# The experts' first rows prepared inside attention's last batch, and the shared expert moved to the front

## The chip, the cores and the metric

The kernel runs on one core of a Trainium2 chip. The metric is the device time of one execution in microseconds. Each engine (PE the matmul engine, DVE the vector engine, ACT the scalar engine, POOL, and SP, which here only issues DMAs) works through its own program in order; they meet through semaphores alone.

## The reference, cut to what matters

`x` has 8 batches of 256 rows of 256 numbers, 2048 rows in all. Two layers follow one another:

```python
x = x + xattn(layernorm(x), ctx, ...)      # 16 heads of 16, image keys and text keys, two softmaxes
x = x + ffn(layernorm(x), ...)

# ffn, for h = layernorm(x):
scores = softmax(h @ gate_weight.T); topk_w, topk_idx = top_k(scores, 6)       # 64 slots
flat = w_dense[:, inv_mapping]; scalar = flat.sum(-1); soft = softmax(where(flat == 0, -1e9, flat))
y = sum over 8 experts of scalar * expert(h, soft)                             # low-rank mixes, silu(gate) * up, down
sh = silu(h @ sh_gate_W.T) * (h @ sh_up_W.T) @ sh_down_W.T                     # shared expert, 352 wide
return y + sh
```

The context length of these inputs is short, so the kernel takes the branch `few_attention` (four tiles of keys).

## The kernel before, in words

`build` loads the weights and chooses with a branch on a register between `few_attention` and `everything` (the long path, with its code between the two), and then runs `ffn`. All inputs and outputs of matmuls that need more than single-pass accuracy are split: a value is cast to `fp32r` (the high part, `xhi`), and the low part (`xlo`) is the value minus the high part; a product takes three passes (high x high, high x low, low x high).

**Attention.** `few_attention` is a written-out schedule: time is counted in slots, 16 to a batch, and the table `WHEN` says in which slot of its batch each step is due. Every engine walks through the same slots in the same order and executes what is due for it, in the order in which its loop lists the steps. Batch 7's slots begin with 112. In a slot PE computes one pair of score tiles for the maxima (`maxima`, L965), DVE reduces it (L1274, L1275), and PE may overwrite it only then; PE computes a second pair seven slots later (`scores`, L951) and ACT takes its exponentials (L1107). Turned queries and keys go through two PSUM banks in turn (`T_BANKS`, `T_ORDER`); `take` waits until the bank's content of two uses ago has been copied. In slot 124 the output projection of batch 6 (`project_out`, L1071) and its addition to x (`output`, L1300) are due besides. The statistics of x for the second layernorm are gathered batch by batch (`second_stats`), and those of rows 0 to 1023 are finished in batch 3's last slots (`second_scale`). For the last batch no next batch's projections are due.

**Experts.** `ffn` begins as a new block when attention's last output has been added to x. Rows are treated in two halves `h` (1024 rows, 8 tiles of 128), each with two chunks of 512:

- `norm(h)` on DVE (four tiles, L1986) and ACT (four, L1850) writes normalised rows into `xn[h]` (the memory of `WB`); `transposes(h)` on PE (L1619) turns them; `rows(h)` on ACT (L1859) copies them to `xT[h]` (the memory of `sg` and `hh`); `high_half(h)` on DVE (L1995) casts to `xhi`; `low_half(h)` on POOL (L1548) subtracts to `xlo`.
- The shared expert's weights `SHW` are loaded by SP (L1497), cast on DVE to `SHhi` (L2134) and subtracted on POOL to `SHlo` (L1592).
- Routing: `logits_turned(h)` (L1628), `logits(h)` (L1634), on DVE `shifted(h)` (L2003, L2004), on ACT `logits_exp(h)` (L1867), on DVE `largest(h)` (top eight of eight tiles L2010, sum, replacement L2014, weights L2017, L2018), then `dense_turned`, `picked` (L1648), the second softmax, and the weights' trip through DRAM.
- Shared expert: twelve units `sh_gate_up(u)` of 12 matmuls each (L1668), three per chunk; ACT's `sh_silu(u)` (L1890), DVE's `sh_hidden(u)` (L2054), `sh_down(ch)` (L1683) and `sh_add(ch)` (L2061).
- Then 32 units (8 experts x 4 chunks) of the routed experts, L1693 to L1769 on PE.

The order of the opening is written out by hand on each engine. On PE it was:

```python
transposes(0)
logits_turned(0)
logits(0)
sh_gate_up(0)
sh_gate_up(1)
transposes(1)
sh_gate_up(2)
logits_turned(1)
sh_gate_up(3)
```

On DVE it was `norm(0)`, statistics of the last batch, constants, the cast to `SHhi`, `high_half(0)`, `shifted(0)`, `scale`, `norm(1)`, `sh_hidden(0)`, `largest(0)`, `sh_hidden(1)`, `high_half(1)`, `sh_hidden(2)`, `high_w1(0)`, `shifted(1)`, `sh_hidden(3)`, `largest(1)`, and so on.

Of the kernel before, what the change touches and what calls it, by code (L numbers as in the profile page):

```python
# [100 lines left out]
def attention(nc, g, NT, tag):  # L101
# [666 lines left out]
    div=(15, 19, 23, 26), att=(27,), wo=(28,), ln2=(32, 33))  # L768
WHEN_FIRST = dict(kv=(-22, -20, -18, -16), rms=(-15,), prime_q=(-14, -14), high_q=(-10,), prime_k=(-13, -13, -13, -13),
# [3 lines left out]
T_ORDER = ("qt2", "kt", "qt1", "xn", "q", "kv")  # L773
# [7 lines left out]
def due(slot, what):  # L781

    for b in range(B):
        for i, at in enumerate(WHEN_FIRST.get(what, WHEN[what]) if b == 0 else WHEN[what]):
            if slot == PERIOD * b + at:
                yield b, i


def few_attention(nc, g, sctx):

    bank, pair, x1, idf = g["bank"], g["pair"], g["x1"], g["idf"]
    NT, S, HP = NT_SHORT, NT_SHORT + 1, HEADS // 2
    kind = [0 if k < MIXED else 1 if k == MIXED else 2 for k in range(NT)]
    slots = [[k] if k < MIXED else [k, k + 1] if k == MIXED else [k + 1] for k in range(NT)]
    with ExitStack() as ctx:
# [5 lines left out]

        KT, QX1, QX2 = sb("KT", [P, HP, NT * P], F32R), sb("QX1", [P, HP, SQ], F32R), sb("QX2", [P, HP, SQ], F32R)
        Ktok = [sb(f"Ktok_{j}", [P, NT, HEADS, BLOCK]) for j in range(2)]
        Qtok = [sb(f"Qtok_{j}", [P, QT, HEADS, BLOCK]) for j in range(2)]
        Vx = [sb(f"Vx_{j}", [P, S, HEADS, HD + 1]) for j in range(3)]
        PT = sb("PT", [P, 8, 2, 2, SQ])
        ctxT = [sb(f"ctxT_{j}", [P, S, 2, P]) for j in range(2)]
        xn, xnT = sb("xn", [P, QT, D]), sb("xnT", [P, 2, SQ])
        q, kf = [sb(f"q_{j}", [P, QT, D]) for j in range(2)], [sb(f"kf_{j}", [P, NT, D]) for j in range(2)]
# [15 lines left out]
        t_full, t_free = [[sem(f"t_{n}{j}") for j in range(2)] for n in ("full", "free")]  # L825
        kb_done, acc, rms_seed, rms_done, plc = sem("kb_done"), sem("acc"), sem("rms_seed"), sem("rms_done"), sem("plc")
# [37 lines left out]
        with nc.Block() as block:  # L864
            @block.sync
            def _(sp):
# [17 lines left out]
                for j in range(2):  # L884
                    sp.wait_ge(ctx_in[j], 16 * (B // 2))

            @block.gpsimd
            def _(pool):
# [36 lines left out]

                for t in Ktok + Qtok:
                    pool.memset(t[:, :, :, 48:64], 0.0).then_inc(zeroed, 1)
                for slot in range(FIRST, LAST):
# [6 lines left out]
                    for b, i in due(slot, "high_k"):  # L935
                        if i == 0:
                            low_keys(b)
                            add_bias(b)

            @block.tensor  # L940
            def _(pe):
# [53 lines left out]
                def rows_turned(b):  # L995
# [7 lines left out]
                    ins.then_inc(filled("xn", b), 1)  # L1003

# [70 lines left out]
                for slot in range(FIRST, LAST):  # L1075
# [14 lines left out]
                    for b, k in due(slot, "kv"):  # L1090
                        project_keys(b, k)
                        if b == 0 and k == NT - 1:
                            bias_out()
                    for b, gr in due(slot, "pv"):
# [9 lines left out]
            def _(act):  # L1104
# [51 lines left out]
                for slot in range(FIRST, LAST):  # L1156
# [24 lines left out]
            def _(dve):  # L1181
# [119 lines left out]

                stats_of(0, range(QT))
                stats(0, 1)
                for slot in range(FIRST, LAST):
# [35 lines left out]
                    for b, i in due(slot, "ln2"):  # L1340
# [3 lines left out]
                        elif i == 1 and b == B // 2 - 1:  # L1344
                            second_scale(dve, c, g, 0)
# [25 lines left out]
T_BANK = ((4, 5, 6, 7), (4, 6, 7, 4))  # L1371
# [7 lines left out]

def ffn(nc, g, out):  # L1380
# [3 lines left out]
    with ExitStack() as ctx:  # L1384
        def sb(n, s, d=F32):
            return ctx.enter_context(nc.sbuf_tensor(n, s, d))

        def sem(n):
            return ctx.enter_context(nc.semaphore("f_" + n))

        xhi, xlo = sb("xhi", [P, 2, TOK], F32R), sb("xlo", [P, 2, TOK], F32R)
        sums = sb("sums", [P, NTOK, EXPERTS])
        W1, MU = sb("W1", [P, 2, W1C]), sb("MU", [P, 2, P])
        W1hi = [sb(f"W1hi_{j}", [P, 2, W1C], F32R) for j in range(2)]
        W1lo = [sb(f"W1lo_{j}", [P, 2, W1C], F32R) for j in range(2)]
        QB = [sb(f"QB_{j}", [P, 2 * P]) for j in range(2)]
        QS = [sb(f"QS_{j}", [P, 2 * P]) for j in range(2)]
        DW = [sb(f"DW_{j}", [P, 2, D]) for j in range(2)]
        DS = [sb(f"DS_{j}", [P, D]) for j in range(2)]
        DA = [sb(f"DA_{j}", [P, 2, E_ALL]) for j in range(2)]  # L1400
        WB = [sb(f"WB_{j}", [P, TOK]) for j in range(2)]
        WT = [sb(f"WT_{j}", [P, TOK], BF16) for j in range(2)]
        WM = [sb(f"WM_{j}", [P, W1C], BF16) for j in range(2)]
# [1040 lines left out]
```

## Time and profile before

| | |
|---|---|
| three runs | 943.37 us median (943.14 to 945.63) |
| profiled execution | 941.63 us; its span from first to last instruction 939.8 us |
| busy, share of the span | PE 861.3 us (92%), DVE 585.0 (62%), ACT 416.5 (44%), POOL 142.0 (15%) |
| mean granted clock of PE | 0.978 of full speed |
| DMA | 37.87 MB, 40 GB/s in the mean |

The profiled execution's time is 1.8 us more than its span, which is what lies before the first and behind the last instruction. Busy shares are means over the whole span. In the page's 40 slices (23.5 us each) PE is at 9 tenths nearly everywhere; it drops to 7 and 5 in the two slices from 399 to 446 us, where attention ends and the experts begin.

### The profile page before, as it was taken

What the parts mean: (1) busy time and instruction counts of PE and PEld (TensorE: products, weight loads), DVE (VectorE), ACT (ScalarE), POOL (GpSimd) and SP (SyncE); (2) the same over time, 40 slices, a digit from 0 to 9 for tenths busy, and PEclk for the clock granted to TensorE, in tenths of its full rate; (3) what the DMA queues carried; (4) which work ended last, traced back from release to release, by engine and by line L of the source; (5) the groups of instructions that cost most, each with busy time, mean ns of one, the idle gap of its engine ahead of it and who ended that gap; (6) DMA issues with size and microseconds to landing.
All of it is one profiled execution on the core that took longest, in us unless ns stands there. A gap on an engine that the chain in (4) does not pass through costs nothing.

```text
span 939.8 us, 14272 instructions
## 1 busy us (share of the span) xinstructions
PE 861.3 (92%) x5612; PEld 581.1 (62%) x5612; DVE 585.0 (62%) x1276; ACT 416.5 (44%) x705; POOL 142.0 (15%) x209
## 2 busy tenths in 40 slices
PE   3688999999999998875899999999999999999997
PEld 2344555555555555543577667777777777777776
DVE  2777676767677767742984366564657565656654
ACT  1446676767676767752361132222223222222321
POOL 1412121212121212000521011110202020111100
PEclk9899999999999999995999999999999999999999
DMA  5400100000000000002203400313122130403002
GB/s 160 135 29 1 29 1 29 1 29 1 29 1 1 2 1 1 2 1 81 62 6 86 116 29 17 74 45 74 45 55 63 27 92 1 101 17 74 1 15 75
DMA packets 20900, 37.87 MB, mean 40 GB/s; under 512 B 3964, under 2 KB 14844, under 8 KB 19804
## 3 DMA queue, kind: packets, MB, share of 16 engines
q1 hardware_dynamic: 20684, 35.85, 14.3%
q8 instruction: 46, 0.75, 0.4%
q10 hardware_dynamic: 144, 1.05, 0.3%
q14 instruction: 26, 0.21, 0.1%
HBM read 33.48 MB, written 3.41 MB: 39 GB/s over the span
## 4 chain that ended last, share of the span: by engine, by line
PE 46%; DVE 5%; ACT 1%; DMA 1%; issue 0%; SPq 0%; DVEq 0%
PE psum L1710 15%; PE psum L1769 11%; PE psum L1701 5%; PE psum L1749 3%; PE psum L1740 3%; PE psum L1742 3%; PE psum L1724 2%; PE psum L1683 2%; PE psum L1668 1%; PE psum L1693 1%; DVE xhi L1995 1%; DMA SHW<-in_sh_up_gateT 1%; DVE shh L2054 0%; DVE left L2014 0%; DVE top L2010 0%
## 5 line engine op out<-in xcount | busy, mean ns | idle before, releaser
L1107 ACT ACTIVATE s_PT<-psum 128x1024 f32<-128x1024 f32 x128 | 132.5, 1035 | 55.7 <-PE psum L951 54.2
L1274 DVE TENSOR_REDUCE s_mx<-psum 128x2 f32<-128x514 f32 x128 | 88.2, 689 | 55.0 <-PE psum L965 54.1
L2123 DVE SCALAR_TENSOR_TENSOR x<-psum,sums,x 128x256 f32<-128x256 f32 x128 | 56.0, 479 | 69.7 <-PE psum L1769 68.7
L1896 ACT ACTIVATE sg<-psum 128x512 f32<-128x512 f32 x32 | 19.1, 598 | 154.8 <-PE psum L1742 154.8
L1275 DVE TENSOR_REDUCE s_mx<-psum 128x2 f32<-128x510 f32 x128 | 86.7, 677 | 0.0
L965 PE MATMUL psum<-s_KT,s_QX 49*128 49x512 f32 x256 | 64.3, 499 | 21.8 <-DVE s_mx L1275 19.5
L1043 PE MATMUL psum<-s_PT,s_Vx 128*17 128x256 f32 x1280 | 78.6, 392 | 1.1 <-ACT s_PT L1107 1.1
L1022 PE MATMUL psum<-wkv,s_ctxT 128*128 128x512 f32 x160 | 77.7, 620 | 1.9 <-ACT s_Vx L1144 1.5
L1710 PE MATMUL psum<-xhi,W1hi 128*128 128x512 f32 x192 | 66.5, 427 | 0.0
L965 PEld LDWEIGHTS psum<-s_KT,s_QX 49*128 49x128 f32 x256 | 24.0, 184 | 68.6 <-DVE s_mx L1275 34.7
L1914 ACT ACTIVATE awhi<-aw 128x512 fp32r<-128x512 f32 x32 | 20.2, 632 | 97.2 <-DVE aw L2094 97.2
L1769 PE MATMUL psum<-DWhi,hhi 128*128 128x256 f32 x256 | 58.0, 309 | 2.4 <-DVE hlo L2084 2.4
L1710 PE MATMUL psum<-xlo,W1hi 128*128 128x512 f32 x192 | 59.8, 392 | 0.0
L1710 PE MATMUL psum<-xhi,W1lo 128*128 128x512 f32 x192 | 59.6, 392 | 0.0
L951 PE MATMUL psum<-s_QX,s_KT 53*128 53x256 f32 x512 | 53.5, 287 | 4.1 <-ACT s_PT L1107 4.0
L1043 PEld LDWEIGHTS psum<-s_PT,s_Vx 128*17 128x17 f32 x1280 | 35.2, 100 | 34.0 <-issue 8.5
L2084 DVE TENSOR_TENSOR hlo<-hh,hhi 128x512 fp32r<-128x512 f32 x64 | 53.9, 880 | 0.7 <-ACT hhi L1924 0.7
L951 PEld LDWEIGHTS psum<-s_QX,s_KT 53*128 53x128 f32 x512 | 46.2, 187 | 13.1 <-ACT s_PT L1107 5.7
L1769 PE MATMUL psum<-DWhi,hlo 128*128 128x256 f32 x256 | 51.7, 283 | 0.0
L1769 PE MATMUL psum<-DWlo,hhi 128*128 128x256 f32 x256 | 51.6, 284 | 0.0
L1769 PEld LDWEIGHTS psum<-DWhi,hhi 128*128 128x128 f32 x256 | 41.8, 191 | 14.9 <-issue 13.0
L1022 PEld LDWEIGHTS psum<-wkv,s_ctxT 128*128 128x128 f32 x160 | 29.2, 196 | 31.4 <-issue 27.2
(210 smaller groups left out, 1656.0 us busy)
## 6 DMA issues: line engine op xcount, KB each, us to landing
WB<-w_dram SPq DMA_DIRECT2D x14, 512.0 KB
s_ctxT<-in_ctxT SPq DMA_DIRECT2D x8, 640.0 KB, 3.9
W<-in_w1T SPq DMA_DIRECT2D x8, 512.0 KB, 3.5
DW<-in_downT SPq DMA_DIRECT2D x8, 256.0 KB, 9.7
out<-x SPq DMA_DIRECT2D x8, 256.0 KB, 2.1
x<-in_x SPq DMA_DIRECT2D x1, 1536.0 KB, 11.1
WT<-wp_dram SPq DMA_DIRECT2D x14, 96.0 KB
wkv<-in_wkvT ACTq DMA_DIRECT2D x1, 1024.0 KB
```

What stands on the lines that cost most here:

```text
L951: ins = pe.matmul(bank(2 + a)[:, kk * SQ:(kk + 1) * SQ], KT[BLOCK * a:BLOCK * a + S_ROWS, hp, k * P:(k + 1) * P], QX2[BLOCK * a:BLOCK * a ...
L965: ins = pe.matmul(bank(a), QX1[BLOCK * a:BLOCK * a + M_ROWS, hp, qt * P:(qt + 1) * P], KT[BLOCK * a:BLOCK * a + M_ROWS, hp, :], start=True ...
L1022: ins = pe.matmul(o, ctxT[b % 2][:, s, kk, :], g["wkv"][:, w, kk, :], start=(n == 0), stop=(n == len(todo) - 1))
L1043: ins = pe.matmul(bank(O_BANK)[32 * i:32 * i + HD + 1, SQ * txt:SQ * txt + SQ], Vx[b % 3][:, s, gr * GRP + i, :], PT[:, u % 8, i % 2, k % ...
L1107: act.activation(PT[:, u % 8, :, :, :].rearrange("p a k n -> p (a k n)"), pair(1), ACT.Exp).then_inc(s_free, 1)
L1274: dve.tensor_reduce(mx[:, qt, 2 * hp:2 * hp + 2, 0:1], s_[:, :, 0:IMG], AX, ALU.max)
L1275: dve.tensor_reduce(mx[:, qt, 2 * hp:2 * hp + 2, 1:2], s_[:, :, IMG:NT * P], AX, ALU.max).then_inc(m_free, 1)
L1701: pe.matmul(bank(OUT_A), w[:, k, 3 * P:4 * P], x[:, k, cols], start=(t + k == 0), stop=False)
L1710: pe.matmul(out_bank(n, i), w[:, k, i * P:(i + 1) * P], x[:, k, cols], start=(t + k == 0), stop=False)
L1769: ins = pe.matmul(y_bank(n, half)[:, (i % 2) * D:(i % 2 + 1) * D], h[:, k, i * P:(i + 1) * P], w[:, k, :], start=(t + k == 0), stop=(t + k ...
L2084: dve.tensor_tensor(hlo[:, n % 2, k, :], hh[:, n % 2, k, :], hhi[:, n % 2, k, :].bitcast(F32), ALU.subtract).then_inc(h_lo[k], 1)
L2123: ins = dve.scalar_tensor_tensor(x1[:, t, :], y_bank(n, half)[:, (i % 2) * D:(i % 2 + 1) * D], sums[:, t, f:f + 1], x1[:, t, :], ALU.mult, ...
```

## The change

Part of what stood at the head of `ffn` for the first half of the rows is done by new steps in `few_attention`, in slots of batch 7. The table `FRONT` gives them: `f_norm` in slot 113 (POOL, eight tiles), `f_turn` in slots 120, 122, 124, 126 (four transposes each on PE and one copy on ACT), `f_high` in slots 122, 124, 126, 128 (a cast on DVE, a subtraction on POOL) and `f_shared` in slot 130 (the cast of the shared weights on DVE, the subtraction on POOL). SP loads `SHW` when the last turned keys of batch 7 have been copied. So that the results can stay where the experts read them, the experts' memory is laid out first (`expert_memory`) and attention's buffers are ordered so that those that die first lie over the places written. `f_turn` joins `T_ORDER`, so it takes its turn in the two turning banks. On the long path a new block `front_alone` does the same work after attention; it is not executed here.

In `ffn` the first half's `norm`, `transposes`, `rows`, `high_half`, `low_half` and the split of `SHW` are gone; `sh_gate_up(0)` stands first on PE and waits for nothing, and the orders of the opening are new.

```diff
+FRONT = dict(f_norm=(1,), f_turn=(8, 10, 12, 14), f_high=(10, 12, 14, 16), f_shared=(18,))
-T_ORDER = ("qt2", "kt", "qt1", "xn", "q", "kv")
+T_ORDER = ("qt2", "kt", "qt1", "xn", "q", "kv", "f_turn")
...
 # few_attention, SP
+                copied(sp, "kt", B - 1, HP - 1)
+                sp.dma_start(g["mem"]["SHW"][:], g["sh_up_gateT"]).then_inc(shw_in, 16)
 # few_attention, POOL
+                def front_norm():
+                    pool.wait_ge(stat_done, 5)
+                    copied(pool, "kt", B - 2, HP - 1)
+                    for u in range(LOCAL):
+                        ins = pool.tensor_scalar(f_xn[:, u, :], x1[:, u, :], g["rs2"][:, u:u + 1], g["nm2"][:, u:u + 1],
+                                                 ALU.mult, ALU.add)
+                    ins.then_inc(xn_done, 1)
+                def front_low(i):
...
+                    pool.wait_ge(high_done, i + 1)
+                    copied(pool, "f_turn", B - 1, i)
+                    pool.tensor_tensor(f_xlo[:, k, cols], f_xT[:, k, c, :], f_xhi[:, k, cols].bitcast(F32), ALU.subtract)
+                def front_shared():
+                    pool.wait_ge(high_done, 5)
+                    pool.wait_ge(shw_in, 16)
+                    pool.tensor_tensor(g["mem"]["SHlo"][:], g["mem"]["SHW"][:], g["mem"]["SHhi"][:].bitcast(F32), ALU.subtract)
 # few_attention, PE (after the transposes and projections of a slot, ahead of values, ot, att, wo)
+                def front_turned(i):
+                    c, k = divmod(i, 2)
+                    pe.wait_ge(xn_done, B + 1)
+                    o = take(pe, "f_turn", B - 1, i)
+                    for j in range(CT):
+                        ins = pe.transpose(o[:, j * P:(j + 1) * P], f_xn[:, 4 * c + j, k * P:(k + 1) * P], idf[:])
+                    ins.then_inc(filled("f_turn", B - 1, i), 1)
 # few_attention, ACT
+                    for b, i in due(slot, "f_turn"):
+                        copy_turned("f_turn", b, i, f_xT[:, i % 2, i // 2, :])
 # few_attention, DVE (last in a slot)
+                def front_high(i):
...
+                    copied(dve, "f_turn", B - 1, i)
+                    dve.tensor_copy(f_xhi[:, k, c * CH:(c + 1) * CH], f_xT[:, k, c, :]).then_inc(high_done, 1)
+                def front_shared():
+                    dve.wait_ge(shw_in, 16)
+                    dve.tensor_copy(g["mem"]["SHhi"][:], g["mem"]["SHW"][:]).then_inc(high_done, 1)
 # ffn, SP
-                sp.dma_start(SHW[:], g["sh_up_gateT"]).then_inc(shw_in, 16)
 # ffn, POOL
-                pool.wait_ge(shhi_done, 1)
-                pool.tensor_tensor(SHlo[:], SHW[:], SHhi[:].bitcast(F32), ALU.subtract).then_inc(shlo_done, 1)
-                low_half(0)
-                low_half(1)
+                low_half()
 # ffn, PE
-                    if u == 0:
-                        pe.wait_ge(shlo_done, 1)
-                    pe.wait_ge(lo_done, 2 * (ch + 1))
+                    if ch >= 2:
+                        pe.wait_ge(lo_done, 2 * (ch - 1))
...
-                transposes(0)
+                sh_gate_up(0)
                 logits_turned(0)
+                sh_gate_up(1)
                 logits(0)
-                sh_gate_up(0)
-                sh_gate_up(1)
-                transposes(1)
+                transposes()
                 sh_gate_up(2)
 # ffn, ACT
-                norm(0)
-                rows(0)
+                sh_silu(0)
                 logits_copy(0)
+                norm()
+                sh_silu(1)
+                rows()
                 logits_exp(0)
-                sh_silu(0)
-                norm(1)
-                sh_silu(1)
-                rows(1)
                 sh_silu(2)
...
                 for u in range(8, SH_N * NCH):
                     sh_silu(u)
-                    if u == 8:
-                        high_mix(0)
+                high_mix(0)
 # ffn, DVE
-                norm(0)
                 second_stats(dve, c, g, range(NTOK - QT, NTOK))
+                scale()
+                norm()
...
-                dve.wait_ge(shw_in, 16)
-                dve.tensor_copy(SHhi[:], SHW[:]).then_inc(shhi_done, 1)
-                high_half(0)
+                sh_hidden(0)
                 shifted(0)
-                scale()
-                norm(1)
-                sh_hidden(0)
+                sh_hidden(1)
+                high_half()
                 largest(0)
-                sh_hidden(1)
-                high_half(1)
                 sh_hidden(2)
```

## Rows read from the trace of the kernel before

**Rows 1.** The chain of waits, 380 to 500 us (start, duration, what).

```profile
439.69 5.83 DMA SHW<-in_sh_up_gateT
...
446.51 5.32 DVE xhi L1995 x4
...
493.71 2.80 PE psum L1668 x12
```

**Rows 2.** Busy time by window: PE, PEld, DVE, ACT, POOL, then PEclk, DMA share, GB/s.

```profile
366.00:374.00 8.00, 6.82 (x60) 3.46 (x60) 4.25 (x12) 3.69 (x5) 1.19 (x1) 0.79 0.01 2
...
442.00:452.00 10.00, 8.01 (x28) 4.55 (x28) 8.13 (x13) 3.39 (x6) 5.41 (x3) 0.56 0.96 305
452.00:462.00 10.00, 8.17 (x42) 6.47 (x43) 9.48 (x33) 6.40 (x11) 3.63 (x3) 1.00 0.01 2
```

**Rows 3.** Timeline of PE (start, duration, line, what, idle before and releaser).

```profile
442.29 3.68 PE L1619 MATMUL psum<-idf,WB 128*128 128x128 f32 x16 [6.66 <-DVE WB L1986]
446.74 3.68 PE L1628 MATMUL psum<-sg,gw 128*64 128x512 f32 x8 [0.78 <-ACT sg L1859]
451.11 0.65 PE L1634 MATMUL psum<-idf,turned 128*128 128x128 f32 x4 [0.69 <-ACT turned L1863]
453.09 0.71 PE L1668 MATMUL psum<-xhi,SHhi 128*128 128x512 f32 x2 [1.32 <-POOL xlo L1548]
...
459.55 2.31 PE L1619 MATMUL psum<-idf,WB 128*128 128x128 f32 x16 [0.62 <-DVE WB L1986]
...
464.61 1.94 PE L1628 MATMUL psum<-hh,gw 128*64 128x512 f32 x8
...
473.34 1.16 PE L1648 MATMUL psum<-pick,turned 128*128 128x128 f32 x8
```

**Rows 4.** Timeline of DVE, 372 to 475 us.

```profile
373.17 0.69 DVE L1274 TENSOR_REDUCE s_mx<-psum 128x2 f32<-128x514 f32 x1 [3.05 <-PE psum L965]
...
404.41 0.69 DVE L1300 TENSOR_TENSOR x<-psum,x 128x512 f32<-128x512 f32 x1 [1.02 <-PE psum L1071]
...
408.78 0.69 DVE L1274 TENSOR_REDUCE s_mx<-psum 128x2 f32<-128x514 f32 x1 [0.60 <-PE psum L965]
...
435.74 0.69 DVE L1300 TENSOR_TENSOR x<-psum,x 128x512 f32<-128x512 f32 x1 [5.65 <-PE psum L1071]
440.85 1.38 DVE L1986 TENSOR_SCALAR WB<-x,mv,rs 128x256 f32<-128x256 f32 x4 [4.42 <-issue]
...
453.86 0.69 DVE L2004 TENSOR_TENSOR sc<-psum,m 128x512 f32<-128x512 f32 x1
...
460.01 1.11 DVE L2010 MAX8 top<-sc 128x8 f32<-128x66 f32 x8
...
464.30 0.69 DVE L2018 TENSOR_TENSOR pk<-left,s 128x512 f32<-128x512 f32 x1
...
465.51 3.61 DVE L1995 CAST xhi<-hh 128x512 fp32r<-128x512 f32 x4
...
472.84 1.13 DVE L2010 MAX8 top<-sc 128x8 f32<-128x66 f32 x8
```

**Rows 5.** Timeline of ACT, around the seam.

```profile
440.33 2.08 ACT L1850 ACTIVATE WB<-x,nm,rs 128x256 f32<-128x256 f32 x4 [8.53 <-issue]
...
455.24 1.28 ACT L1890 ACT_TABLE_LOAD   x1
```

**Rows 6.** Timeline of POOL, around the seam.

```profile
437.17 1.01 POOL L1588 MEMSET sc<- 128x528 f32 x2 [69.98 <-POOLq L864]
...
446.59 3.54 POOL L1592 TENSOR_TENSOR SHlo<-SHW,SHhi 128x1536 fp32r<-128x1536 f32 x1 [7.91 <-DVE SHhi L2134]
```

**Rows 7.** Instructions on tile xhi, 440 to 475 us: duration ns min/median/max, times, forms.

```profile
L1995 DVE CAST xhi<-sg x4: 420/1484/3653, 446.4 to 451.7; 128x512 fp32r<-128x512 f32 x4
L1548 POOL TENSOR_TENSOR xlo<-sg,xhi x4: 1299/1440/1467, 450.1 to 454.3; 128x512 fp32r<-128x512 f32 x4
```

**Rows 8.** Groups of POOL's instructions, 60 to 437 us: busy, mean ns, idle before.

```profile
L897 POOL TENSOR_SCALAR s_xn<-x,s_rx,s_nm 128x256 f32<-128x256 f32 x10 | 5.6, 565 | 6.9 <-DVE s_nm L1197 6.9
```

More of the change, by code:

```diff
@@ L781, in due @@
 def due(slot, what):
-    for b in range(B):
+    for i, at in enumerate(FRONT.get(what, ())):
+        if slot == PERIOD * (B - 1) + at:
+            yield B - 1, i
+    for b in range(B if what in WHEN else 0):
         for i, at in enumerate(WHEN_FIRST.get(what, WHEN[what]) if b == 0 else WHEN[what]):
@@ L791, in few_attention @@
     bank, pair, x1, idf = g["bank"], g["pair"], g["x1"], g["idf"]
+    f_xn, f_xT, f_xhi, f_xlo = g["mem"]["f_xn"][0], g["mem"]["xT"][0], g["mem"]["xhi"], g["mem"]["xlo"]
     NT, S, HP = NT_SHORT, NT_SHORT + 1, HEADS // 2
@@ L938, in _ @@
                             add_bias(b)
+                    for _ in due(slot, "f_norm"):
+                        front_norm()
+                    for _, i in due(slot, "f_high"):
+                        front_low(i)
+                    for _ in due(slot, "f_shared"):
+                        front_shared()
             @block.tensor
@@ L1093, in _ @@
                             bias_out()
+                    for _, i in due(slot, "f_turn"):
+                        front_turned(i)
                     for b, gr in due(slot, "pv"):
@@ L1370 @@
 ROUTE_BANK = (5, 6)
[L1371 removed]
+T_BANK = (4, 6, 7, 4)
 SH_Y = (4, 7)
@@ L1396, in ffn @@
[L1396 to L1403, printed above, removed]
-        mu_w, part, terms = sb("mu_w", [P, W1C]), sb("part", [P, W1C], BF16), sb("terms", [P, 2])
@@ L1412, in ffn @@
-        m8, s8 = two("m8", [P, LOCAL * EXPERTS, 1]), two("s8", [P, LOCAL * EXPERTS, 1])
-        mv, rs, nm = g["mv2"], g["rs2"], g["nm2"]
-        gw, inv = sb("gw", [P, 2, E_ALL]), sb("inv", [P, E_ALL], I32)
-        invf, pick = sb("invf", [P, 2, E_ALL]), sb("pick", [P, 2, E_ALL])
-        with ExitStack() as shared:
-            ss = lambda n, s, d=F32: shared.enter_context(nc.sbuf_tensor(n, s, d))
-            SHW = ss("SHW", [P, 2, 2 * PADDED])
-            shh = [ss(f"shh_{j}", [P, SH_N, CH]) for j in range(2)]
-            sh_sg = ss("sh_sg", [P, 2, CH])
-            SHhi, SHlo = ss("SHhi", [P, 2, 2 * PADDED], F32R), ss("SHlo", [P, 2, 2 * PADDED], F32R)
-            SHD = ss("SHD", [P, SH_N, D])
@@ new lines, in ffn @@
+        (sc, left, turned, fl, fm, pk, parts, m1, s1, top, m8, s8, gw, inv, invf, pick) = [
+            g["mem"][n] for n in ("sc", "left", "turned", "fl", "fm", "pk", "parts", "m1", "s1", "top", "m8", "s8", "gw", "inv", "invf",
+                           "pick")]
+        (shh, sh_sg, SHhi, SHlo, SHD, QBhi, QBlo, hhi, awhi, awlo, hlo, DWhi, DWlo) = [
+            g["mem"][n] for n in ("shh", "sh_sg", "SHhi", "SHlo", "SHD", "QBhi", "QBlo", "hhi", "awhi", "awlo", "hlo", "DWhi", "DWlo")]
+        mv, rs, nm = g["mv2"], g["rs2"], g["nm2"]
```

216 lines of the change are left out of this document (148 added, 68 removed).

## The prediction

> **What bounds the kernel now.** I read the page first: PE is busy 92% of the span, so the only large sum to be won lies in the few slices where it stands. The lowest of the 40 slices after the start, 7, 5 and 8 tenths from 399 to 470 us, lie at the seam between attention and the experts. Then the chain of waits for the seam [rows 1]: after attention's last output it does not run through PE at all. It goes over the transfer of SHW, its cast and four casts of xhi (5.32 us), then POOL's first subtractions, for which PE's first gate_up matmul waits 1.32 us (the row at 453.09) [rows 3]. The windows say what PE gets meanwhile [rows 2]: in 442 to 452 its granted clock is 0.56 (mostly the 1.2 GHz level), in 452 to 462 it is 1.00 (2.4 GHz) and DVE is busy 9.48 of 10 us. The timelines give the pieces. PE [rows 3] waits 6.66 us for the first normalised rows, turns them in 3.68 us, runs the routing logits in 3.68 us, and starts gate_up at 453.09. Attention's last output ends at 435.74 + 0.69 = 436.43 [rows 4]. From there to the first gate_up pass 16.7 us. From 453 on PE and DVE are both nearly full and PE hangs on DVE's results (the exponentials before the second top-k at 472.84 are followed on ACT by the copy that PE needs for its matmul at 473.34) [rows 3, 4]. So a gain here is what DVE's chain through shifted, high_half and largest is moved forward by, not what PE alone could do. Behind 488 the chain is PE, with waits that move along with it.
>
> **The part added to attention.** In batch 7's slots come four groups of transposes on PE, four copies on ACT, four casts on DVE, eight normalisations and four subtractions on POOL, then the cast and the subtraction of the shared weights, and on SP the load of SHW.
> - f_norm: 8 x 0.565 us on POOL [rows 8] = 4.5 us, issued behind the last bias addition. POOL has nothing else then, and DVE stands 3.05 us before 373.17 waiting for PE [rows 4], so what POOL's port might hold back there has room. Cost 0.
> - f_turn: four transposes are a quarter of 3.68 us at half rate [rows 3], so 0.46 us at full rate. In slots 120, 122 and 126 PE stands waiting for DVE's maxima and this fills the hole: 0. In slot 124 the group goes ahead of project_out of batch 6, and DVE stands idle 1.02 us for exactly that (the row at 404.41) [rows 4]: +0.46.
> - f_high: a cast of 128x512 takes 0.42 us where POOL is quiet [rows 7]. In slot 124 it goes between that output and the next maxima, which PE has ready: +0.42 and a little for its waits. In slot 122 it delays maxima whose successor waits longer for PE; in 126 it fits into DVE's wait of 0.60 us for PE (the row at 408.78) [rows 4]; slot 128 is behind the last maxima. Cost 0 each.
> - POOL's four subtractions (1.44 us each) [rows 7], SHlo (3.54 us) [rows 6], the SHhi cast and the SHW load (5.83 us) [rows 1] end well before 436. The SHhi cast may hold the next divide up, which nothing waits for at once. Cost 0.
> Sum +0.9 us. Bounds: 0 if all fits in holes; if each of the four steps cost its transposes and cast in full, 4 x 0.88 = 3.5 us. I take the middle reading, as only slot 124 has both its neighbours waiting.
>
> **The part at the seam.** Attention's end moves to 437.3. What follows, with the old end 436.43:
> 1. The first instruction of DVE comes 4.42 us behind the end [rows 4] with no wait on it but issue, ACT's 3.9 us [rows 5], POOL's 0.74 us [rows 6]. PE's is not seen, as it waited for DVE until 442.29, 5.86 us behind. PE's program is a long one like DVE's and ACT's, so I take 4.4: PE at 441.8. Bounds 0.7 and 5.9.
> 2. gate_up(0) has no wait left. 12 matmuls take 2.80 us at full rate [rows 1], 5.6 at half. The clock is at half since PE stood. How long it stays: from 442.29 it stayed low until 442 + 2 x 10 x (1 - 0.56) = 450.8, 8.5 us with pauses of 0.8 and 0.7 us in it [rows 2, 3]. In 366 to 374, where PE works on without a pause, the low stretch is 2 x 8 x (1 - 0.79) = 3.4 us [rows 2]. Now PE has no pause either, but comes out of a long idle stretch; I take 5.5. So gate_up(0) ends at 447.4.
> 3. logits_turned(0) 1.94 us at full rate [rows 3] to 449.3, gate_up(1) to 452.1, logits(0) 0.6 [rows 3] to 452.7.
> 4. DVE: shifted(0) is two operations of 0.69 [rows 4]: 454.1; sh_hidden(1) 0.7: 454.8. Then high_half, now in front of largest(0): 3.6 us [rows 4], not 5.3 [rows 1], because SHlo is not beside it: 458.4. largest(0) takes 464.99 - 460.01 = 5.0 us [rows 4]: 463.4.
> 5. From the end of largest(0) to the start of largest(1) were 472.84 - 464.99 = 7.85 us. In it lay one sh_hidden (0.6) and high_half (3.6), which now run before: 3.65 are left. largest(1) starts at 467.0 instead of 472.84: **5.8 us earlier**, with the 0.9 us in it.
> The removed operations are not counted again: norm(0), transposes(0) (3.68), its copies and casts leave exactly these places.
>
> **What hides beside it.** DVE's statistics, scale and norm of the second half end near 448, before PE turns them at 452.7. ACT loads its tables two more times (exp between silu's) at 1.28 us each [rows 5]: copies end near 455.7, load and exp end near 457.6, DVE asks at 458.4. That cover is 0.8 us; without it each microsecond costs one. PE after 452.7 has 2.3 for transposes(1) [rows 3], three gate_up of 2.8, 1.94, about 0.9 of small ones = 13.5, so 466.2, and waits about 1 us for DVE's side. high_mix(0), moved behind all silus, is needed only after the last gate_up, two base groups and more. SP no longer issues SHW at the seam, which brings W1 forward; nobody waits.
>
> By the row of the longest low stretch the sum is 5.8 - 1.4 = 4.4 us; by the shortest it is 5.8 + 1.0 = 6.8. Here the Trainium skill ("TensorE: Matmul & The Clock Gate", Part 1, What's actually happening) says that the slow clock is the default and steady activity lifts it; that would put the rise inside gate_up(0), as in my sum, rather than at 8.5 us. Whether the trace agrees is open: the long low stretch had pauses, the short one none.
>
> On the first instruction at the seam the same notes have a rule ("Runtime: NRT & Kernel Launch", Instruction fetch mechanics): a taken branch out of the loaded pages makes an engine fetch code before it goes on. That speaks against PE starting at once, and ACT and DVE agree with 3.9 and 4.4 us; with POOL's 0.74 the sum would be larger.
>
> **Time.** The profiled execution took 941.63 us, 1.7 below the median of the runs, 943.37. 941.63 - 5.8 = 935.8 for a profile; on the runs' scale 943.37 - 5.8 = **937.6 us**.
>
> **Rivals.**
> - A, my sum (5.8, with 4.4 to 7 as its own range: 936.4 to 939.0). Chance 0.50.
> - B, PE starts with POOL's lag (3.7 us sooner), or the clock rises at 3.4 us (1.0), and the chain in step 3 follows. logits_turned(0) waits for the small constants, issued behind attention's end, so not all comes through; gain 7 to 9.5, 935.2 as its middle. For it: nothing shows PE's own lag. Against: both other long programs lag. Chance 0.18.
> - C, the gain is eaten on DVE and ACT: high_half at 5.3 to 6.8 us beside POOL (1.7 to 3.2 more), the exp late by its table load, the clock low for 8.5 us (1.4). Gain 1 to 2.8, 941.5. For it: casts of 3.65 us [rows 7]. Against: those lay beside SHlo, which is gone, and the second high_half took 3.6. Chance 0.20.
> - D, slower: POOL and DVE hold each other up inside attention. One cast took 3653 ns against 420 [rows 7], when POOL's 3538 ns operation [rows 6] ran. POOL is given 4.5 + 5.8 + 3.5 = 13.8 us in the last batch. If DVE's chain stood for all of it, attention would end 13.8 later and, less the 6.7 us of the seam, the kernel would take 943.37 + 7.1 = 950.5. It decides from 6.7 us held on the path. Against: what paces that batch are reductions out of PSUM, and POOL's work sits where DVE waits for PE. The Trainium skill ("SBUF — State Buffer", Who interferes with whom) has it that a DVE reduction never contends with GpSimd while a cast does, the whole instruction long; by that only the four casts are at risk, and my sum stays. Chance 0.06.
> - E, nothing comes out: PE's first work in the experts waits for something else at the seam (its code, late as DVE's plus the pages behind) so that gate_up(0) starts past 446. 943. Chance 0.06.
>
> **How the numbers follow.** About 0.3% (2.8 us) is the least that a measurement of this kernel tells from no change. Faster by more than that, below 940.54: A, B and a quarter of C: 0.73. Within: the rest of C, and E: 0.21. Slower: D: 0.06. The range leaves out D, E and the far ends of B and C: 934.0 to 941.5.
>
> **What would show it.** Right: no wait at all before the first gate_up matmul, at about 441.8 and at half rate; logits_turned(0) at full rate; the first maxima of the scores on DVE near 452.7; high_half 3.6 us, ahead of the top-k; largest(1) near 467; attention's last output at about 436.7 (start). The last batch's slots otherwise unchanged, with one slot 0.9 longer. Wrong: L965's waits longer than 0.6 throughout the last batch (D); a first PE start past 443 (E); exp behind a table load with DVE idle before its top-k (C).

## The result and the profile after

| | before | changed |
|---|---|---|
| median of six runs each | 943.25 us (940.2 to 945.63) | 932.48 us (928.92 to 935.62) |
| ratio, 95% interval | | 0.9877 (0.9849 to 0.9906) |
| profiled execution, its span | 941.63, 939.8 us | 932.31, 930.5 us |
| mean granted clock of PE | 0.978 | 0.987 |

The change gains 10.8 us by the medians and 9.3 between the two profiled executions; 5.8 were forecast, and 932.48 lies below the range (934.0 to 941.5).

The chain of waits of the changed kernel, 400 to 500 us (start, duration, what), answers to [rows 1]:

```profile
435.97 4.38 issue
440.35 5.04 PE psum L1792 x12
445.39 1.87 PE psum L1753 x8
447.25 2.99 PE psum L1792 x12
450.24 0.45 PE psum L1759 x4
...
450.79 0.70 DVE m L2117
451.51 0.69 DVE sc L2118
452.20 0.60 DVE shh L2168
452.80 3.52 DVE xhi L2110 x4
456.32 1.03 DVE top L2124 x8
...
464.45 1.13 DVE top L2124 x8
```

The transfer of SHW and the casts behind it are gone. What is left is a lag with no wait in it (4.38), gate_up(0), logits, gate_up(1), and then DVE's chain to the second top-k. The windows answer to [rows 2]:

```profile
440.00:450.00 10.00, 9.65 (x32) 6.47 (x33) 5.47 (x25) 3.49 (x7) 0.00 (x0) 0.76 0.76 219
450.00:460.00 10.00, 10.00 (x55) 7.11 (x53) 9.11 (x34) 7.06 (x10) 5.42 (x4) 1.00 0.07 24
```

PE's timeline, 408 to 446 us, attention's last values and output projection (L1092, L1120) and the experts' first matmuls, answers to [rows 3]:

```profile
410.31 2.35 PE L1092 MATMUL psum<-s_PT,s_Vx 128*17 128x256 f32 x40
418.18 3.64 PE L1092 MATMUL psum<-s_PT,s_Vx 128*17 128x256 f32 x40
426.62 2.35 PE L1092 MATMUL psum<-s_PT,s_Vx 128*17 128x256 f32 x40 [1.11 <-ACT s_PT L1158]
...
432.89 1.99 PE L1120 MATMUL psum<-wo,s_attT 128*128 128x256 f32 x8 [0.69 <-ACT s_attT L1205]
440.35 1.22 PE L1792 MATMUL psum<-xhi,SHhi 128*128 128x512 f32 x2 [5.47 <-issue]
...
443.93 1.00 PE L1792 MATMUL psum<-xlo,SHhi 128*128 128x512 f32 x2
444.77 0.61 PE L1792 MATMUL psum<-xhi,SHlo 128*128 128x512 f32 x2
445.32 1.94 PE L1753 MATMUL psum<-sg,gw 128*64 128x512 f32 x8
```

gate_up(0) starts at half rate (1.05 us a pair, later 0.62) and is at full rate 4.4 us after PE took up work. DVE's timeline answers to [rows 4]:

```profile
373.95 0.69 DVE L1327 TENSOR_REDUCE s_mx<-psum 128x2 f32<-128x514 f32 x1 [2.65 <-PE psum L1006]
...
405.48 0.69 DVE L1353 TENSOR_TENSOR x<-psum,x 128x512 f32<-128x512 f32 x1 [1.33 <-PE psum L1120]
...
410.19 0.69 DVE L1327 TENSOR_REDUCE s_mx<-psum 128x2 f32<-128x514 f32 x1 [0.26 <-PE psum L1006]
...
416.59 3.00 DVE L1346 TENSOR_TENSOR s_att<-s_at 128x128 f32<-128x128 f32 x1
...
434.99 0.69 DVE L1353 TENSOR_TENSOR x<-psum,x 128x512 f32<-128x512 f32 x1 [3.50 <-PE psum L1120]
439.71 0.75 DVE L1423 BATCH_NORM_STATS2 bn<-x 128x6 f32<-128x256 f32 x2 [4.03 <-issue]
...
450.79 0.69 DVE L2117 TENSOR_REDUCE m<-psum 128x8 f32<-128x512 f32 x1 [4.04 <-PE psum L1759]
...
452.72 3.61 DVE L2110 CAST xhi<-hh 128x512 fp32r<-128x512 f32 x4
456.24 1.11 DVE L2124 MAX8 top<-sc 128x8 f32<-128x66 f32 x8
...
461.74 0.68 DVE L2179 CAST W1hi<-W 128x1024 fp32r<-128x1024 f32 x1
...
464.45 1.13 DVE L2124 MAX8 top<-sc 128x8 f32<-128x66 f32 x8
```

These rows and [rows 4] split the gain into stretches. From the maxima at 373 to the output of batch 6 it is 31.24 us before and 31.53 now; from there to the last maxima 4.37 and 4.71; together **0.63 us** dearer. From the last maxima to the last output it is 26.96 and 24.80: **2.16 less**. From the last output to the second top-k, 37.10 and 29.46: **7.64 less**. Up to 373 the changed execution was 0.78 later, and behind the second top-k 0.93 shorter. 7.64 + 2.16 + 0.93 - 0.63 - 0.78 = 9.3. I call the third stretch the tail and the fourth the seam. In 440 to 450 PE is busy 9.65 of 10 us, where in 442 to 452 it had 8.01 at a clock of 0.56.

POOL's part, in its own timeline, answers to [rows 6]:

```profile
367.95 4.39 POOL L939 TENSOR_SCALAR WB<-x,rs,nm 128x256 f32<-128x256 f32 x8
...
414.12 1.92 POOL L954 TENSOR_TENSOR xlo<-sg,xhi 128x512 fp32r<-128x512 f32 x1 [2.84 <-DVE xhi L1364]
416.00 3.44 POOL L959 TENSOR_TENSOR SHlo<-SHW,SHhi 128x1536 fp32r<-128x1536 f32 x1
```

While SHlo was computed, one DVE instruction of attention, the sum `s_att` (L1346, the row at 416.59), took 3.00 us; the other three of the last slots took 0.29. Nothing waited for it: DVE then stood 4.97 us for PE.

### The profile page after: what moved, and what is told of

Same layout as the page of the kernel before. It is cut to its first block, busy times and chain, and to the rows that moved or that the text cites. A ratio compares the mean times of both kernels' runs of the same rounds, so it can differ in the third digit from the quotient of the medians.

```text
span 930.5 us, 14276 instructions
## 1 busy us (share of the span) xinstructions
PE 857.1 (92%) x5612; PEld 578.9 (62%) x5612; DVE 581.0 (62%) x1272; ACT 416.6 (45%) x703; POOL 146.0 (16%) x217
## 3 DMA queue, kind: packets, MB, share of 16 engines
q10 hardware_dynamic: 144, 1.05, 0.3%
## 4 chain that ended last, share of the span: by engine, by line
PE 48%; DVE 4%; issue 1%; ACT 1%; DVEq 0%
PE psum L1834 15%; PE psum L1893 11%; PE psum L1825 5%; PE psum L1873 3%; PE psum L1864 3%; PE psum L1866 3%; PE psum L1792 2%; PE psum L1848 2%; PE psum L1807 2%; PE psum L1817 1%; DVE shh L2168 0%; DVE xhi L2110 0%; DVE left L2128 0%; DVE top L2124 0%; PE psum L1753 0%
## 5 line engine op out<-in xcount | busy, mean ns | idle before, releaser
L1327 DVE TENSOR_REDUCE s_mx<-psum 128x2 f32<-128x514 f32 x128 | 88.3, 690 | 53.6 <-PE psum L1006 52.7
L1092 PE MATMUL psum<-s_PT,s_Vx 128*17 128x256 f32 x1280 | 78.3, 391 | 1.1 <-ACT s_PT L1158 1.1
L1092 PEld LDWEIGHTS psum<-s_PT,s_Vx 128*17 128x17 f32 x1280 | 35.1, 100 | 33.7 <-issue 8.3
L1688 POOL TENSOR_TENSOR W1lo<-W,W1hi 128x1024 fp32r<-128x1024 f32 x8 | 19.2, 2401 | 195.4 <-ACT W1hi L2030 191.6
```

The costliest lines, as they stand in the source:

```text
L1092: ins = pe.matmul(bank(O_BANK)[32 * i:32 * i + HD + 1, SQ * txt:SQ * txt + SQ], Vx[b % 3][:, s, gr * GRP + i, :], PT[:, u % 8, i % 2, k % ...
L1327: dve.tensor_reduce(mx[:, qt, 2 * hp:2 * hp + 2, 0:1], s_[:, :, 0:IMG], AX, ALU.max)
```

## The experiments

"Seam" is always the time from the start of attention's last output to the start of the second top-k, in the kernel's own trace. The tail's column is from the last maxima (L1274, L1327) to that output.

| kernel | time, ratio to before (95%) | tail | seam |
|---|---|---|---|
| before, four traces | | 26.96, 24.92, 26.72, 26.96 | 37.10, 38.18, 37.85, 37.30 |
| changed, four traces | | 24.80, 24.92, 28.30, 24.85 | 29.46, 29.42, 29.18, 29.59 |
| changed again | 932.97, 0.990 (0.9861 to 0.9938) | 24.92 | 29.42 |
| layout only | 941.80, 0.9989 (0.9965 to 1.0012) | 26.85 | 37.13 |
| shared only | 939.06, 0.9961 (0.9943 to 0.9978) | 24.92 | 32.86 |
| rows only | 943.43, 0.9992 (0.9963 to 1.0022) | 27.90 | 37.89 |
| rows, weights sooner | 941.59, 1.0008 (0.9987 to 1.0029) | 27.89 | 34.74 |
| routing first | 932.86, 0.9913 (0.9882 to 0.9943) | 24.82 | 32.43 |
| branches exchanged | 930.74, 0.989 (0.9854 to 0.9926) | 24.92 | 24.23 |
| before, exchanged | 941.34, 1.0002 (0.9978 to 1.0026) | 26.86 | 34.72 |
| dummies in the tail | 935.05, 0.9918 (0.9885 to 0.995) | 26.58 | 30.32 |
| experts in both branches | 932.51, 0.9906 (0.9882 to 0.993) | 24.85 | 23.96 |
| constants early too | 936.75, 0.9936 (0.9912 to 0.9961) | 27.94 | 23.05 |

**The changed kernel again**, unedited.

> The changed kernel once more, to see in a second trace where PE's low-rate stretches fall. Theory S (the whole gain is made at the seam by the chain being shorter, 7.5 us, and the rest of 10.8 is chance): attention's last output again starts within 1 us of 435, but the low stretches in attention's tail fall elsewhere; time 932 to 936. Theory C (the four groups of transposes keep PE's clock up, so the last values and the output projection run at full rate every time): the last values group again takes 2.35 us and the output projection 1.99 us, where they took 3.93 and 3.78 before; time 931 to 933.

932.97 us beside 942.57 of before: 9.6 us less. Seam and tail are within 0.12 us of the first trace, but in the tail the first values are at half rate (4.04 us) and not the second ones. The last values and the projection are at full rate, as C says, and the time fits S as well, so this trace does not decide between them.

**Layout only**: the kernel before in the new memory order.

```diff
+        g["mem"] = expert_memory(nc)
...
-                    if u == 8:
-                        high_mix(0)
+                high_mix(0)
                 high_down_weights(0)
```

> The kernel before with nothing moved, only its memory laid out as in the changed kernel (and the cast of the expert mix weights behind all silus, which that layout needs). Theories S and C both say no change: 943, within 2 us. A theory L (the new addresses help the reads and writes) would have it faster by more than 3 us, 940 or less.

941.80 us, seam 37.13: no change that can be measured, as S and C both say.

**Shared only**: the layout kernel with SHW loaded and split in attention, the rows still at the seam.

```diff
+                copied(sp, "kt", B - 1, HP - 1)
+                sp.dma_start(g["mem"]["SHW"][:], g["sh_up_gateT"]).then_inc(shw_in, 16)
...
+                    if slot == PERIOD * (B - 1) + 18:
+                        front_shared()
```

> The layout of e2, and of the change only the shared weights: loaded, cast and subtracted inside attention's last batch. Theory S: the chain at the seam loses the transfer and the SHlo subtraction, but PE still turns the first half and runs the routing at half rate first, so gate_up(0) starts at about 451.8 instead of 453.1 and the time falls by 1.4 to 2.5 us, to about 941.3. A theory W (the transfer of SHW was the seam's whole cost): 5 us or more faster, 938 or less. Theory C says nothing beyond S here.

939.06 us, 3.5 less; the seam is 4.2 to 5.3 shorter than in the traces of before. That is more than S said (941.3) and less than W (938 or less). gate_up(0) starts 13.8 us behind the start of attention's last output (450.75), where before it was 17.4, so 3.5 us sooner and not 1.3. Two things meet: nothing waits for POOL any more (1.32 us before), and in this trace the logits run at full rate (`logits_turned(0)` in 1.94 us instead of 3.68). The second is no work of the edit, as the second trace of before has it too; there PE waited 3.54 us for POOL instead, and gate_up(0) gained nothing by it.

**Rows only**: the changed kernel with the weights loaded and split at the seam, and routing first on PE, ACT and DVE.

```diff
 # few_attention: SP's load of SHW and both front_shared() are gone
 # ffn
+                sp.dma_start(SHW[:], g["sh_up_gateT"]).then_inc(shw_in, 16)
+                    if u == 0:
+                        pe.wait_ge(shlo_done, 1)
-                sh_gate_up(0)
                 logits_turned(0)
-                sh_gate_up(1)
                 logits(0)
+                sh_gate_up(0)
+                sh_gate_up(1)
                 transposes()
```

> The other half of the change: the first half's rows are normalised, turned and split inside attention, the shared weights are loaded and split at the seam as before, and routing stands first on PE. Theory S: gate_up(0) waits for SHlo until about 450, the second top-k starts near 467.5 (472.84 before), 5 to 6 us faster, 937.5. Theory C adds its 2 us of attention's tail, as the transposes are in: 935.5. Theory W: 2 us or less faster.

943.43 us: no gain, where S said 937.5 and C 935.5, though norm, transposes, copies and casts of 1024 rows had left the seam. PE's timeline of this kernel, 444 to 462 us:

```profile
445.02 3.68 PE L1745 MATMUL psum<-sg,gw 128*64 128x512 f32 x8 [7.83 <-DMA terms<-in_term_rows]
449.40 1.12 PE L1751 MATMUL psum<-idf,turned 128*128 128x128 f32 x4 [0.70 <-ACT turned L1977]
454.51 1.22 PE L1786 MATMUL psum<-xhi,SHhi 128*128 128x512 f32 x2 [3.99 <-POOL SHlo L1709]
455.52 1.06 PE L1786 MATMUL psum<-xlo,SHhi 128*128 128x512 f32 x2
...
460.64 0.65 PE L1786 MATMUL psum<-xlo,SHhi 128*128 128x512 f32 x2
```

Two new waits replace the old one: 7.83 us for the constants and 3.99 for SHlo, and because PE stands twice, gate_up runs at half rate to 460.6. Early rows without early weights are worth nothing here; the shared part alone does a good part of the work, and the seam's gain of the whole change (8.2) is more than the sum of the two alone (4.7 and none). This kernel differs from the changed one in the order of the opening too; what that is worth is under **Routing first**.

**Rows, weights sooner**: the same, SHW first in SP's queue and its cast ahead of `scale` on DVE.

```diff
+                sp.dma_start(SHW[:], g["sh_up_gateT"]).then_inc(shw_in, 16)
                 sp.dma_start(gw[:], g["gate_wT"]).then_inc(c_in, 16)
...
                 second_stats(dve, c, g, range(NTOK - QT, NTOK))
+                dve.wait_ge(shw_in, 16)
+                dve.tensor_copy(SHhi[:], SHW[:]).then_inc(shhi_done, 1)
                 scale()
```

> The kernel with the rows alone prepared early, now with the shared weights first in SP's queue at the seam and their cast on DVE ahead of scale and norm. In that kernel's profile gate_up(0) began at 454.5 behind SHlo, and ran at half rate. Theory (the split of the shared weights stands on the path once the rows are ready, so early rows are worth nothing without early weights): the split ends about 4.6 us sooner, gate_up(0) at about 450, and the kernel gains 3 to 4.6 us on 943.4: 939 to 940.5. Rival (the lost time is the clock, which stays low because PE stands twice before gate_up): gate_up(0) earlier but still at half rate, 942 or more.

The wait for SHlo is gone and gate_up(0) starts 13.2 us behind attention's last output instead of 17.2. PE now waits longer for the constants, which stand behind SHW (8.12 us, to 448.46), so it still starts gate_up at half rate. The seam is 3.1 us shorter, but the median is at that of before (941.59 beside 941.78). It lies between the forecast (939 to 940.5) and the rival (942 or more), nearer the rival, whose half rate it shows. Against before it is no faster than rows only (ratios 1.0008 and 0.9992).

**Routing first**: the changed kernel with `logits_turned(0)`, `logits(0)` ahead of the two gate_up on PE, likewise on ACT and DVE.

```diff
-                sh_gate_up(0)
                 logits_turned(0)
-                sh_gate_up(1)
                 logits(0)
+                sh_gate_up(0)
+                sh_gate_up(1)
                 transposes()
```

> The changed kernel with the old order of the opening: routing's logits first on PE, then gate_up(0) and gate_up(1), and the same on ACT and DVE. If the order is worth much (theory O: filling the half-rate start with a unit that waits for nothing), this loses 3 us or more, 935.5 or slower. By the working of the chain (S) PE starts 2 us later, behind the routing weights' landing, but DVE gets the logits earlier and two table loads fall away: the second top-k starts within 1 us of 464.45 and the time stays within 2 us of the changed kernel's, 932.

932.86 us, no difference that can be measured from the changed kernel, although its seam is 3 us longer: logits_turned waits 7.87 us for the constants and runs at half rate (3.68 us). That trace came to attention's end 3 us earlier, so that its second top-k, forecast within 1 us of 464.45, stands at 464.43 by luck. By the median the order alone cannot be shown to matter; by the seam it is worth 3.0 us. Compared with shared only, which has the same order of PE's work (32.86), the early rows shorten the seam by only 0.4, or by some 2.1 as an estimate if the logits of shared only had been at half rate too (1.7 us more). So with the weights early, a good part of what the rows bring is that gate_up(0) can be put first, where it fills the time until the constants have landed. These are single traces.

**Branches exchanged**: the code of the short attention stands directly ahead of that of the experts, and the jump is made at the kernel's start.

```diff
-            with nc.If(few > 0):
-                few_attention(nc, g, ctx)
-            with nc.Else():
+            with nc.If(few < 1):
                 with ExitStack() as ectx:
                     everything(nc, g, ectx)
                 front_alone(nc, g)
+            with nc.Else():
+                few_attention(nc, g, ctx)
```

> The changed kernel with the two branches swapped in the code, so that the experts' code follows the executed branch directly. If PE's 4.7 us, DVE's 4.0 us and ACT's late first instruction at the seam come from the jump over the other branch, they shrink to about POOL's 0.75 us and gate_up(0) starts about 3.7 us earlier; 2.5 to 3.7 us faster than the changed kernel, 929.5, less what the jump now costs at the kernel's start (0 to 2 us, mostly behind the load of x). If they come from something else (the block's barrier, the table load), nothing changes: 932.

PE's timeline of this kernel at the seam (attention's last output is at 438.28):

```profile
436.18 1.99 PE L1120 MATMUL psum<-wo,s_attT 128*128 128x256 f32 x8 [0.69 <-ACT s_attT L1205]
439.31 0.70 PE L1792 MATMUL psum<-xhi,SHhi 128*128 128x512 f32 x2 [1.14 <-PEq L871]
...
443.43 1.94 PE L1753 MATMUL psum<-sg,gw 128*64 128x512 f32 x8 [1.11 <-DMA terms<-in_term_rows]
```

gate_up(0) starts 0.34 us behind the output's end instead of 4.67, at full rate. And DVE's at the start:

```profile
12.99 0.75 DVE L1240 BATCH_NORM_STATS2 s_bn<-x 128x6 f32<-128x256 f32 x2 [5.20 <-issue]
```

In the changed kernel this stands at 8.62, and PE's first matmul at 14.72 instead of 17.86: 3.1 us of the 5.2 gained at the seam go back. 930.74 us lies within the forecast, 929.5 plus up to 2 for the start.

**Before, exchanged**: the same exchange in the kernel before.

> The same swap in the kernel before. There gate_up(0) hangs on the transfer of SHW, issued by SP without delay, and on POOL behind it; engines that come 4 us sooner wait for it all the same. Expected within 1 us of 943 (S). If the seam was bound by the engines' own late start and not by that chain, it gains 2.5 us or more, 940.5.

941.34 us: nothing, as S says; seam 34.72, start 2.5 us later.

**Dummies in the tail**: eight transposes of the identity into a free bank in each of slots 128 to 140.

```diff
+                    if slot - PERIOD * (B - 1) in range(16, 29):
+                        for j in range(8):
+                            pe.transpose(bank(0)[:, j % 4 * P:(j % 4 + 1) * P], idf[:], idf[:])
```

> The changed kernel with eight more transposes of the identity, whose result nobody reads, in each of the last batch's slots 128 to 140, into a bank that is free by then. If low-rate stretches in attention's tail cost time (C), they vanish: the granted clock is 1.00 up to attention's end and its last output starts 1.3 us or more earlier than in the changed kernel, 931. If PE's clock there costs nothing because ACT sets the pace (rival), the dummies at best change nothing and at worst delay PE, 932 to 935.

The tail is at full rate throughout, but the dummies stand ahead of real work in PE's order: it takes 26.58 us instead of 24.8. 935.05 us, as the rival has it (932 to 935), and not C's 931.

**Experts in both branches**: the changed kernel without a jump at the start or at the seam.

```diff
             with nc.If(few > 0):
                 few_attention(nc, g, ctx)
+                ffn(nc, g, out)
             with nc.Else():
...
                 front_alone(nc, g)
-        ffn(nc, g, out)
+                ffn(nc, g, out)
```

> The changed kernel with the code of the experts put once behind the short attention and once behind the long one, so that no engine jumps over the long path either at the start or at the seam. Theory (the jump itself is the 4.4 us before the experts' first instruction): the seam is as in the kernel with the branches exchanged (first gate_up under 0.5 us behind attention's last output, at the full clock, second top-k about 24.2 us behind that output) and the 3.3 us that exchange lost at the kernel's start don't arise: 930.7 - 3.3 = 927.5 us, attention's last output at about 435. Rival: what was lost at the start came from the program's greater reach or the code's place and arises here too: 930.7. Second rival: at the seam the code of a freshly entered block is late in any case: 932.5, as the changed kernel.

Seam 23.96 us, start 0.9 later only, the second top-k at 457.25. Yet 932.51 us, where 927.5 was forecast. DVE's timeline of its end:

```profile
921.11 0.88 DVE L2237 SCALAR_TENSOR_TENSOR x<-psum,sums,x 128x256 f32<-128x256 f32 x2 [0.56 <-PE psum L1893]
```

and that of the changed kernel:

```profile
927.03 0.88 DVE L2237 SCALAR_TENSOR_TENSOR x<-psum,sums,x 128x256 f32<-128x256 f32 x2 [0.56 <-PE psum L1893]
```

The spans end at 929.0 and 930.5, so 7.0 and 2.6 us behind the last addition. The jump over the long path is now the last thing that the engines do, and I put the 4.4 us down to it. Besides, the time of three of the six executions is 3.7 to 3.9 us more than their span, where it is 1.7 to 1.9 in every one of the changed kernel; why is open. None of the three places is free, and neither of the two versions is faster than the changed kernel by more than these runs can tell.

**Constants early too**: the kernel with the experts in both branches, with gw and the terms loaded in attention's last batch.

```diff
+                sp.dma_start(g["mem"]["gw"][:], g["gate_wT"]).then_inc(g["c_in"], 16)
+                sp.dma_start(g["mem"]["terms"][:], g["term_rows"]).then_inc(g["c_in"], 16)
```

> The same, with the routing weights and the two term constants loaded in attention's last batch, into memory of their own. With the branches exchanged logits_turned(0) still waited 1.11 us for these constants. Theory (PE paces the opening once it starts at once): up to 1.1 us less than the kernel without this step, so 926.5. Rival (DVE's statistics and norm of the second half, and its chain of 29 operations, pace it): no difference that can be measured, 927.5.

logits_turned no longer waits and the seam is the shortest of all, 23.05. The median is 4.2 us worse, 936.75, against 926.5 and 927.5 of theory and rival; in six of its twelve runs the mean clock was 0.978. Its trace reaches the last maxima 4.3 us later (412.77 against 408.44) and has a tail of 27.94, and the 4.3 us lie ahead of the moved transfers: 2.7 up to the output of batch 0 (134.16 against 131.47) and 1.6 between the outputs of batches 5 and 6 (41.51 and 39.89). The windows from 40 to 60 us of the kernel with the experts in both branches and of this one:

```profile
40.00:60.00 20.00, 14.72 (x46) 6.98 (x46) 13.32 (x33) 8.91 (x24) 4.70 (x4) 0.83 0.05 6
40.00:60.00 20.00, 15.84 (x44) 7.34 (x42) 11.58 (x29) 7.42 (x23) 4.33 (x4) 0.72 0.04 6
```

**More traces of both kernels**, unedited: one of before beside the last three kernels, then two of each in turn on another chip.

> The kernel before, once more, for a second trace of attention's last slots. Theory (where the clock falls in these loosely filled slots is a matter of phase that this kernel settles one way): the last two groups of values or the output projection at half rate again, clock 0.976 to 0.980, second top-k about 37 us behind attention's last output. Rival (chance of the one execution): full rate as in the changed kernel, attention's last output about 2 us sooner and a clock of 0.983 or more.

> The kernel before, a third trace. Theory (chance of the execution): from the last maxima's end of issue to the last output 24.2 to 24.3 us or 26.2 to 27.3 us, either way as likely; the second top-k 37 to 38 us behind the last output. Rival (the old order falls to the low clock there in most executions): 26 us or more again.

> The changed kernel, a third trace. Theory (chance): 24.2 us or 26 to 27.3 from last maxima to last output; second top-k 29.4 us behind the last output in any case. Rival (the change keeps the clock up in the last slots): 24.2 to 24.3 again.

> The kernel before, a fourth trace; the same two expectations as for the third.

> The changed kernel, a fourth trace; the same two expectations as for the third.

They took 944.09, 938.85, 939.14, 941.02 and 932.33 us. The first fits neither of its two expectations: it is the only one of before with a short tail, but also the slowest, with a mean clock of 0.976, as it reached the last maxima 3.3 us later than the first trace of before (412.08 against 408.78). It has its last values and output projection at full rate:

```profile
421.48 2.35 PE L1043 MATMUL psum<-s_PT,s_Vx 128*17 128x256 f32 x40
428.62 2.35 PE L1043 MATMUL psum<-s_PT,s_Vx 128*17 128x256 f32 x40 [1.12 <-ACT s_PT L1107]
...
434.90 1.99 PE L1071 MATMUL psum<-wo,s_attT 128*128 128x256 f32 x8 [0.69 <-ACT s_attT L1154]
```

The changed kernel's third trace has them at half rate, and took 939.14 us where its fourth took 932.33:

```profile
421.69 2.35 PE L1092 MATMUL psum<-s_PT,s_Vx 128*17 128x256 f32 x40
428.84 4.04 PE L1092 MATMUL psum<-s_PT,s_Vx 128*17 128x256 f32 x40 [1.12 <-ACT s_PT L1158]
...
436.80 3.78 PE L1120 MATMUL psum<-wo,s_attT 128*128 128x256 f32 x8 [0.69 <-ACT s_attT L1205]
```

So both kernels do it both ways, against C and against the rival of the changed kernel's third trace, and the short tail is no work of the change as such. The seams stay apart in all eight traces: 37.6 in the mean before, 29.4 after, and the widest spread within one kernel is 1.1.

Over the four traces of each kernel the mean spans are 939.6 and 932.1 us, 7.5 apart. The seam gives 8.2 of that and the tail 0.7; 1.4 are lost up to the last maxima, 0.63 of them in the new steps; behind the second top-k both take 466.3. Where traces of one kernel differ is not everywhere: the output of batch 0 comes at 130.5 to 134.1 us, from there to that of batch 3 all eight take 140.4 to 140.6, and from the output of batch 5 to that of batch 6 it is 39.6 in one trace and 41.2 to 41.6 in the others.

## Why the prediction was wrong, step by step

**Right.** The mechanism (A), and that nothing waits ahead of gate_up(0). PE's lag was taken as 4.4 us from DVE's and is 4.67 [rows 4]; the two kernels with the jump elsewhere show that it belongs to the jump. This agrees with the rule of the Trainium skill ("Runtime: NRT & Kernel Launch", Instruction fetch mechanics) that a taken branch out of the loaded pages stalls an engine until its target is fetched. high_half stands alone and takes 3.61 (3.6 forecast), largest(0) 4.98 (5.0). The exponential is done at 455.2, ahead of the top-k at 456.24, so that cover held. Attention's own slots were to cost 0.9 and cost 0.63. Of D one part came true: POOL held an instruction of DVE. It was none of the four casts, which I took to be the only ones at risk, but `s_att`, a sum of two tiles, 2.7 us longer beside SHlo; as nothing waited for it, it cost no time on the path. B's conditions did not occur, as PE's lag was 4.67 and the clock rose after 4.4 us.

**Too small in the seam.** Forecast 6.7 us (5.8 with the 0.9 in it), measured 7.64 in the first pair and 8.2 between the means of four. Of the 0.94 in the first pair, 0.56 is gate_up(0), sized at 5.6 us and 5.04 long, since the clock was back after 4.4 us and not 5.5; 0.42 is the last step, sized at 3.65 and 3.23 long (461.22 to 464.45), because the cast of W1 took 0.60 us where it had taken 1.1 before; the steps between cancel nearly. With the 1.7 us that attention ended sooner than forecast (last output at 434.99, not 436.7), largest(1) stands at 464.45 and not at 467.

**The step that failed is the last, the time itself**: 943.37 - 5.8 took the rest of the kernel as unchanged. In the profiled pair the rest gave 2.31 us: the tail 2.16, the end 0.93, less 0.78 at the start. The tail's part is matmuls at half or full rate (the output projection 3.78 against 1.99 us, the transposes ahead of it 1.02 against 0.66); the end's is not kept, as four traces of each kernel have the same mean there. So a term for the clock in the stretches outside the seam was put at nothing. The wait of 5.65 us ahead of the last output [rows 4] stood among my rows, and I did not ask what it is at full rate: 3.50 in the changed kernel's. A further 1.45 us is that the profiled execution of before lay 1.6 below the median of its six runs and that of the changed kernel 0.2 below its own. 5.8 + 0.94 + 0.27 + 2.31 = 9.32, and with 1.45 it is 10.77. How much of the last two terms is the change's and how much the draw of these executions is not shown: the spans of four traces each differ by 7.5.

**What stays open.** Seam and slots account for 7.6 us (8.2 - 0.63). The medians say 10.8 and 9.6, in two comparisons. The other 2 to 3 us go with the mean clock, 0.978 in most runs of before and 0.987 in most of the changed kernel: by the span that is 2 x 0.022 x 940 = 41 us and 2 x 0.013 x 930.5 = 24 us at the low level. Part of that lies inside the seam and is in its 8.2. The tail was long in three traces of four before and in one of four after, too few to say that the change shifts the odds. The constants' experiment does not show it either: its seam is 0.9 us shorter and its median 4.2 longer, but in its trace 4.3 us arose ahead of the moved transfers. I did not find what decides it.

## What to carry to other kernels

When two traces are compared across a seam, measure each stretch from an event inside the same trace (last output to second top-k): these differed by at most 1.1 us within a kernel, while the changed kernel's whole time differed by 7.2 between its traces (931.94 to 939.14). When work is moved out of a seam, look for the second chain that ends just behind it: rows without weights gained nothing, weights without rows 3.5 us, both 9.6 to 10.8. Part of that is the new order (3.0 us of the seam), which is possible only when the rows are ready. And give a loosely filled stretch ahead of the edit its own term, with the clock at both levels, in the range.

## What the runs showed of the hardware

With the jump over the long path at the seam PE started 4.67 us behind attention's output, and 0.34 us behind it without; with the jump at the kernel's start PE's first matmul came 3.1 us later, and with the jump at the end the span ran on for 4.4 us more. A sum of two tiles on DVE took 3.00 us instead of 0.29 while POOL computed SHlo.

PE's clock was at the half rate after each long wait at the seam and came back sooner when the work was unbroken: in the changed kernel 4.4 us after PE took up work, while with a wait of 3.99 us behind the first matmuls (rows only) it was low to 460.6, 15.6 us after the first of them. The Trainium skill ("TensorE: Matmul & The Clock Gate", Part 1, What's actually happening) has the slow clock as the default that steady activity lifts; these two traces agree.
